# Joined rest rows in a cross-attention's maxima, and gate and up projections with the weights as the moving operand

## What was changed

In the cross-attention the rests of all four rounds share one tile of 128 rows (its matmul accumulates over four operands), which comes right after the three full tiles of round 0; there are 39 pieces instead of 42. GpSimd makes the joined operand in one operation ahead of the masked queries of rounds 1 to 3. Round 0's maxima are transposed after 11 pieces, and the first tile waits for them and for those of the joined rest. The remaining pieces are spread at three for four tiles, and the tiles use three banks of PSUM up to tile 33 instead of 27. The denominators of rounds 0 to 2 are gathered on VectorE and go through one matmul. Gate and up hold the tokens stationary and move the weights, 384 and 304 columns at a time; the normalisation becomes one factor per token, applied by ScalarE and VectorE; the product is transposed in six tiles and masked for the two experts. Some semaphores are shared by layers 2 and 3.

```diff
-WIDE1 = 27
+WIDE1 = 33
 REST_SLOT = 2 * QUADS - 1
 MAX_ROW = 3 * CHD1
 FULL1 = QUADS * S // P
 REST1 = QUADS * S - FULL1 * P
-ROWS1 = [(0, u) for u in range(FULL1 + 1)] + [(None, FULL1)] + [(r, u) for r in range(1, ROUNDS) for u in range(FULL1)]
+ROWS1 = [(0, u) for u in range(FULL1)] + [(None, FULL1)] + [(r, u) for r in range(1, ROUNDS) for u in range(FULL1)]
 PIECES1 = NP * len(ROWS1)
-LAST1 = [NP * (FULL1 + 1) - 1] + [NP * (FULL1 + 2 + r * FULL1) - 1 for r in range(1, ROUNDS)]
+FIRST1 = [0] + [FULL1 + 1 + (r - 1) * FULL1 for r in range(1, ROUNDS)]
+LAST1 = [NP * (first + FULL1) - 1 for first in FIRST1]
+DEN_ROW = [HQ // 2 + r if r < ROUNDS // 2 else r - ROUNDS // 2 for r in range(ROUNDS)]
...
-GU = [[0, 1, 2], [3, 4], [5]]
+GU_TILES = 3
+GU = [(0, GU_TILES * P), (GU_TILES * P, FF1)]
...
-            return min(PIECES1, AHEAD1 + t + 1 + min(1, max(t, 0) // 4))
+            return min(PIECES1, AHEAD1 + NP * (t // STEP1) + min(NP, t % STEP1 + 1))
...
-                    pe.wait_ge(b["q_p"], 1 + 2 * ROUNDS)
+                    pe.wait_ge(b["q_p"], 4)
                     for q in range(1, ROUNDS):
                         pe.wait_ge(load[f"kst{q}"], 16 * 3 * QUADS)
+                elif r is not None and r > 0 and u == 0 and j == 0:
+                    pe.wait_ge(b["q_p"], 4 + r)
                 wait(pe, b["smax"], n - NP + 1)
                 if r is None:
-                    for q in range(1, ROUNDS):
-                        last = pe.matmul(ps[0:HQ * (ROUNDS - 1), j, 0:k1 - k0], qrest[:, q - 1, :], kst[:, q, k0:k1],
-                                         start=q == 1, stop=q == ROUNDS - 1)
+                    for q in range(ROUNDS):
+                        last = pe.matmul(ps[:, j, 0:k1 - k0], qrest[:, q, :], kst[:, q, k0:k1],
+                                         start=q == 0, stop=q == ROUNDS - 1)
                 else:
-                    c0, c1 = u * P, min((u + 1) * P, QUADS * S)
-                    last = pe.matmul(ps[0:c1 - c0, j, 0:k1 - k0], qf[:, r, c0:c1], kst[:, r, k0:k1], start=True, stop=True)
+                    last = pe.matmul(ps[:, j, 0:k1 - k0], qf[:, r, u * P:(u + 1) * P], kst[:, r, k0:k1],
+                                     start=True, stop=True)
...
-                neg1_rows(0 if r == 0 else FULL1 + 2 + (r - 1) * FULL1, FULL1 + 1 if r == 0 else FULL1)
+                neg1_rows(FIRST1[r], FULL1)
...
-                    pe.wait_ge(b["q_z"], 3 if r == 0 else r + 4)
+                    pe.wait_ge(b["q_z"], r + 4)
...
-            def den1(r):
-
-                pe.wait_ge(b["pv_cp"], r + 1)
-                pe.matmul(ps[:, 7, 0:S], densel[:, r, :], csum[:, r, :], start=r == 0, stop=r == ROUNDS - 1)\
-                  .then_inc(b["den_mm"], 1)
+            def den1(last):
+
+                if not last:
+                    pe.wait_ge(b["u_ok"], 2 * (ROUNDS - 1))
+                    pe.matmul(ps[:, 7, 0:S], densel[:, 0, :], dens, start=True, stop=False)
+                else:
+                    pe.wait_ge(b["pv_cp"], ROUNDS)
+                    pe.matmul(ps[:, 7, 0:S], densel[:, 1, :], csum[:, ROUNDS - 1, :], start=False, stop=True)\
+                      .then_inc(b["den_mm"], 1)
 
             keep_warm(3, 3)
             cv_tile(2)
-            for n in range(CHUNKS):
+            for n in range(LAST1[0] + 1):
                 s1_piece(n)
                 keep_warm(1, 3)
-            for n in range(CHUNKS, AHEAD1 - 1):
+            s1_piece(LAST1[0] + 1)
+            neg1(0)
+            for n in range(LAST1[0] + 2, AHEAD1 - 1):
                 s1_piece(n)
-            neg1(0)
+            neg1_rest()
             s1_piece(AHEAD1 - 1)
             for p_ in range(STEPS1 + 1):
                 if p_ < STEPS1:
@@ -812,17 +828,14 @@
                         st1_tile(t)
                         for n in pieces1(t):
                             s1_piece(n)
-                        if i == STEP1 - 2 and p_ == 0:
-                            neg1_rest()
                         if i == STEP1 - 2 and p_ in NEG_STEP:
                             neg1(NEG_STEP[p_])
                 if p_ > 0:
                     for t in range(STEP1 * (p_ - 1), STEP1 * p_):
                         pv1_tile(t)
                 if p_ == STEPS1 - 2:
-                    for r in range(ROUNDS - 1):
-                        den1(r)
-            den1(ROUNDS - 1)
+                    den1(False)
+            den1(True)
...
-            var(4)
+            token_var(4)
             keep_warm(2, 5)
             pe.wait_ge(xe_l, 4)
             pe.wait_ge(load["gu"], 64)
 
-            def gu_batch(i):
-                for g in range(2):
-                    for m in GU[i]:
-                        rows = min(P, FF1 - m * P)
-                        k = (m - GU[i][0]) * S
-                        last = dense(ps[0:rows, 2 * i + g, k:k + S],
-                                     [(wgu[:, g, e, c, m * P:m * P + rows], xe[:, e, c, :])
-                                      for e in range(2) for c in range(C)])
-                    last.then_inc(mm["gu"], 1)
-
-            def down_batch(i):
-                pe.wait_ge(gu_v, i + 1)
-                for c in GU[i]:
-                    rows = min(P, FF1 - c * P)
-                    for m in range(C):
-                        for e in range(2):
-                            last = pe.matmul(ps[:, 6 + m, 0:S], wdown[0:rows, e, c, m * P:(m + 1) * P],
-                                             hexp[0:rows, e, c, :], start=c == 0 and e == 0,
-                                             stop=c == FC1 - 1 and e == 1)
+            def gu_product(h, g):
+                n0, n1 = GU[h]
+                for n, (e, c) in enumerate([(e, c) for e in range(2) for c in range(C)]):
+                    last = pe.matmul(ps[0:S, 2 * h + g, 0:n1 - n0], xe[:, e, c, :], wgu[:, g, e, c, n0:n1],
+                                     start=n == 0, stop=n == 2 * C - 1)
+                last.then_inc(mm["gu"], 1)
+
+            def gu_transposes(h):
+                pe.wait_ge(gu_h, h + 1)
+                for i in range(GU_TILES):
+                    c = GU_TILES * h + i
+                    last = pe.transpose(ps[:, 4 + h, i * S:(i + 1) * S], hprod[:, c * P:(c + 1) * P], ident[0:S, 0:S])
+                last.then_inc(gu_t, 1)
+
+            def down_tile(c):
+                rows = min(P, FF1 - c * P)
+                if c % GU_TILES == 0:
+                    pe.wait_ge(gu_v, c // GU_TILES + 1)
+                for m in range(C):
+                    for e in range(2):
+                        last = pe.matmul(ps[:, 6 + m, 0:S], wdown[0:rows, e, c, m * P:(m + 1) * P],
+                                         hexp[0:rows, e, c, :], start=c == 0 and e == 0,
+                                         stop=c == FC1 - 1 and e == 1)
                 return last
 
-            for i in range(len(GU)):
-                gu_batch(i)
+            gu_product(0, 0)
+            gu_product(0, 1)
+            gu_product(1, 0)
+            gu_transposes(0)
+            gu_product(1, 1)
             pe.wait_ge(load["down"], 64)
-            for i in range(len(GU)):
-                last = down_batch(i)
+            for c in range(FC1):
+                last = down_tile(c)
+                if c == 0:
+                    gu_transposes(1)
             last.then_inc(mm["dn"], 1)
...
-            norm(4, ACT.Silu)
-            for i, ms in enumerate(GU):
-                rows = min(P, FF1 - ms[0] * P)
-                act.wait_ge(gu_h, i + 1)
-                act.activation(gsilu[0:rows, ms[0]:ms[-1] + 1, :], gsilu[0:rows, ms[0]:ms[-1] + 1, :], ACT.Silu)\
-                   .then_inc(gu_silu, 1)
+            norm(4, ACT.Silu, token=1)
+            act.wait_ge(tok_ok, 2)
+            for h, (n0, n1) in enumerate(GU):
+                act.wait_ge(mm["gu"], 2 * h + 1)
+                act.activation(gsilu[:, n0:n1], ps[0:S, 2 * h, 0:n1 - n0], ACT.Silu, scale=rtok[0:S, 1:2]).then_inc(gu_silu, 1)
...
-                rows = HQ * (ROUNDS - 1) if r is None else REST1 if u == FULL1 else P
                 dve.wait_ge(b["s_mm"], n + 1)
-                dve.tensor_reduce(negmin3[0:rows, slot1(n), j:j + 1], ps[0:rows, j, 0:k1 - k0], AX.X, ALU.max)\
+                dve.tensor_reduce(negmin3[:, slot1(n), j:j + 1], ps[:, j, 0:k1 - k0], AX.X, ALU.max)\
                    .then_inc(b["smax"], 1)
                 if r is None and j == NP - 1:
                     dve.wait_ge(b["smax"], n + 1)
-                    dve.tensor_reduce(negs[0:rows, FULL1 + 1, MAX_ROW:MAX_ROW + 1], negmin3[0:rows, REST_SLOT, :], AX.X, ALU.max,
+                    dve.tensor_reduce(negs[:, FULL1, MAX_ROW:MAX_ROW + 1], negmin3[:, REST_SLOT, :], AX.X, ALU.max,
                                       negate=True).then_inc(b["nmax"], 1)
                 if n in LAST1:
-                    first, count = n // NP - u, u + 1
+                    first, count = FIRST1[r], FULL1
                     if r == 0:
```

(131 more changed lines are left out.)

2 lines of the change are left out of this document (removed).

## What the kernel has to compute

```python
ci = rms_norm(hidden_states, ln_post_cross_w)
cq = heads(ci @ cq_w, NH, CHD)                 # 16 heads x 8
ck, cv = jnp.split(encoder_outputs @ ckv_w, 2, axis=-1)
cctx = sdpa(cq, heads(ck, NH, CHD), heads(cv, NH, CHD), causal=False)
hidden_states = hidden_states + cctx @ cdense_w
mi = rms_norm(hidden_states, ln_post_attn_w)
v_out = jax.nn.silu(mi @ v_gate) * (mi @ v_up) @ v_down
l_out = jax.nn.silu(mi @ l_gate) * (mi @ l_up) @ l_down
hidden_states = hidden_states + jnp.where(vm, v_out, l_out)
```

## Baseline

| what | value |
|---|---|
| time, median of 3 | 230.4 us (229.96 to 231.38) |
| profiled execution | 229.52 us |
| its span, slowest core | 227.5 us |
| busy: TensorE, VectorE, ScalarE, GpSimd | 212.0, 130.7, 123.0, 32.3 us |
| granted TensorE clock | 0.998 of full speed |
| chain that ended last, by engine | TensorE 67%, VectorE 14%, ScalarE 5%, DMA 5%, GpSimd 3% |

### Its profile

The page is one execution under the profiler, slowest core; times in us unless marked ns, Lnnn a source line. Parts: engine busy times, 40 slices in busy tenths (PEclk is TensorE's granted clock), DMA queues, the critical chain, the costliest instruction groups (busy, mean ns, idle before and its releaser), DMA issues.

```text
span 227.5 us, 4359 instructions; the slowest of 8 cores (225.4 to 227.5 us)
## 1 busy us (share of the span) xinstructions
PE 212.0 (93%) x1691; PEld 173.6 (76%) x1691; DVE 130.7 (57%) x335; ACT 123.0 (54%) x277; POOL 32.3 (14%) x48
## 2 busy tenths in 40 slices
PE   7698989999999999999999999999999799989991
PEld 6695678879978968898996686567777599848581
DVE  0367976668669657414238749899920536054543
ACT  3372775637659955714456761266688523136663
POOL 3016920020000420093000008300000000000000
PEclk9999999999999999999999999999999999999999
DMA  5972599960000000013344433990000000000000
GB/s 81 315 184 59 189 338 353 321 235 1 3 0 0 0 3 0 17 51 52 67 67 72 66 67 83 327 323 23 3 3 4 0 0 4 0 0 3 0 0 18
DMA packets 9238, 18.95 MB, mean 83 GB/s; under 512 B 1946, under 2 KB 6402, under 8 KB 8706
## 3 DMA queue, kind: packets, MB, share of 16 engines
q1 hardware_dynamic: 9218, 18.68, 28.9%
HBM read 16.35 MB, written 0.10 MB: 72 GB/s over the span
## 4 chain that ended last, share of the span: by engine, by line
PE 67%; DVE 14%; DMA 5%; ACT 5%; POOL 3%; issue 2%; SPq 1%; DVEq 0%; POOLq 0%; ACTq 0%
PE ps L524 10%; PE ps L432 8%; PE ps L501 7%; PE ps L510 7%; DMA ident<-in_ident 5%; PE ps L789 4%; PE ps L775 4%; DVE wide L1297 3%; PE ps L917 3%; PE ps L855 3%; PE ps L742 2%; PE ps L607 2%; PE ps L584 2%; PE ps L615 2%; DVE negmin L1430 2%
## 5 line engine op out<-in xcount | busy, mean ns | idle before, releaser
L524 PE MATMUL ps<-pt,split 128*128 128x384 f32 (+5 forms) x144 | 35.9, 362 | 0.8 <-DVE pt L1318 0.8
L1031 ACT ACTIVATE pt<-ps 128x384 fp32r<-128x384 f32 (+5 forms) x48 | 23.6, 501 | 22.3 <-PE ps L510 22.1
L1318 DVE TENSOR_TENSOR pt<-ps,pt 128x384 fp32r<-128x384 f32 (+5 forms) x48 | 27.1, 570 | 11.7 <-ACT pt L1031 11.4
L501 PE MATMUL ps<-split,qr 128*128 128x512 f32 (+3 forms) x117 | 32.2, 400 | 1.5 <-DVE negmin L1297 1.5
L1138 ACT ACTIVATE wide<-ps 128x400 f32<-128x400 f32 (+1 forms) x48 | 21.0, 505 | 16.2 <-PE ps L775 15.9
L1297 DVE CUSTOM_DVE_ANT_0 wide<-ps,bias 128x512 f32<-128x512 f32 (+3 forms) x39 | 24.6, 653 | 7.5 <-PE ps L501 6.2
L524 PEld LDWEIGHTS ps<-pt,split 128*128 128x128 f32 (+1 forms) x144 | 24.0, 189 | 4.6 <-DVE pt L1318 2.4
L510 PE MATMUL ps<-ident,wide 128*128 128x128 f32 (+1 forms) x156 | 25.0, 273 | 0.7 <-ACT wide L1024 0.7
L1430 DVE TENSOR_REDUCE negmin<-ps 128x1 f32<-128x512 f32 (+5 forms) x42 | 24.9, 647 | 0.9 <-PE ps L742 0.8
L501 PEld LDWEIGHTS ps<-split,qr 128*128 128x128 f32 (+1 forms) x117 | 19.7, 185 | 5.2 <-issue 2.8
L510 PEld LDWEIGHTS ps<-ident,wide 128*128 128x128 f32 (+1 forms) x156 | 19.3, 137 | 5.3 <-issue 1.4
(11 more groups left out here) (225 smaller groups left out, 327.9 us busy)
## 6 DMA issues: line engine op xcount, KB each, us to landing
early<-in_gu SPq DMA_DIRECT2D x4, 688.0 KB, 8.4
early<-in_w SPq DMA_DIRECT2D x2, 1024.0 KB, 13.6
wqkv<-in_qkv SPq DMA_DIRECT2D x2, 768.0 KB, 15.8
split<-bias SPq DMA_DIRECT2D x32, 45.1 KB
early<-in_down SPq DMA_DIRECT2D x2, 640.0 KB, 11.2
early<-in_wq SPq DMA_DIRECT2D x1, 1024.0 KB, 7.9
early<-in_wo SPq DMA_DIRECT2D x1, 1024.0 KB, 11.3
wgate<-in_wgate SPq DMA_DIRECT2D x2, 512.0 KB, 10.5
```

Of the source, the lines that this page charges most:

```text
L501: last = pe.matmul(dst, w[:, col:col + m], v[:, k0:k1], start=i == 0, stop=i == 2)
L524: last = pe.matmul(ps[:, 6, 0:w], lh[0:kr, c, :], rh[0:kr, tt % RING, 0:w], start=c == 0 and i == 0, stop=c == CHUNKS - 1 and i == 2)
L1031: act.activation(pthi[0:kr, tt % RING, 0:w], ps[0:kr, 3 + tt % RING, 0:w], ACT.Copy).then_inc(a["pt_hi"], 1)
L1318: dve.tensor_tensor(ptlo[0:kr, tt % RING, 0:w], ps[0:kr, 3 + tt % RING, 0:w], pthi[0:kr, tt % RING, 0:w].bitcast(FP32), ALU.subtract).then ...
```

## Measured

Faster: a run takes 1.3% less time than it did.

The changed kernel takes 227.36 us (median of 4 runs, 226.78 to 227.88) against 230.18 us for the kernel before beside it (229.84 to 231.38). The ratio is 0.9868, with a 95% interval of 0.9824 to 0.9912. The profiled execution took 226.78 us, its longest span is 225.0 us against 227.5 us, and the granted clock is 0.992 to 0.997 against 0.992 to 0.999. The ratios leave out three executions of the experiments (234.52, 236.04 and 245.99 us) in which one die of the chip ran slower, and so a ratio can differ a little from that of the two medians beside it.

The account below looks back on a forecast made before the run. TensorE or VectorE was taken to set both touched stretches. Cross-attention's about 2.5 us and gate and up's about 0.6 us made about 3 us off 230.4: 227.4 us, range 225.4 to 229.3.

Parts of the forecast that it names:

- The tile stretch: Cross-attention behind the first tile: 2.1 us less, from fewer matmuls, less TensorE waiting and fewer denominator passes.
- The waiting term: Cross-attention behind the first tile: pieces at three for four tiles leave TensorE alone as limit, about 0.9 us less waiting.
- the matmuls and denominators: Cross-attention: three fewer pieces save 0.7 us of TensorE matmuls; denominators falling from six passes to two save 0.5 us.
- The start: Cross-attention before the first tile: GpSimd's masking (2.48 us) leaves the chain of waits, counted as only 0.4 us gained.
- still 13 maxima in all: Cross-attention before the first tile: needing the joined rest's maxima too leaves the count at 13; gain held to 0.4 us.
- Gate and up: Layer's gate and up products: 32 passes over 11,008 columns take 9.2 to 10.0 us against 10.41; sum about 0.6 us gained.
- the token form of the variance: Normalisation for gate and up: one factor per token takes off about 0.3 us.
- transpositions: Behind gate and up: six transpositions of the product add some 0.5 us.
- silu, product and transposition would stand open before the down projection: Between gate and up and down: serial work left uncovered, 1.5 us lost; part of the slower case, chance 0.05.
- The forecast's way to slower: Rest pieces and first tile wait for stacked keys, 2 us; serial work before down, 1.5 us; 232.8 us, chance 0.05.

## Afterwards

### Why the prediction was right, and where its steps were not

The prediction said 227.4 us, and 227.36 us was measured. The main cause of the gain is the cross-attention's tile stretch, from the first tile of the second score product to ScalarE's last copy of the sums: 30.66 us before, 28.82 us after, on every core to 0.06 us. Gate and up give 0.88 us more, and the start, from the first piece to the first tile, takes 0.47 us back. With the cross-attention changed alone the ratio was 0.9922, with gate and up alone 0.9953; their product, 0.9875, is the measured 0.9868 to 0.001. So the direction, the size and the places of the gain hold. The terms, one by one:

1. **The tile stretch** was forecast to lose 2.1 us: 0.7 us of matmuls, 0.9 us of TensorE's waits for VectorE, 0.5 us of denominators. It lost 1.84 us. The mechanism is shown: with the pieces spaced as before, four for four tiles, and the banks and additions that go with it, the stretch was 29.32 us, TensorE's weight loads waited 3.1 us for VectorE instead of 2.0 us, and VectorE was idle 1.0 us instead of 3.8 us ahead of its maxima. The waiting term was mis-sized: the spacing gave 0.50 us net, not 0.9 us, because it made a new wait. VectorE, with nothing in hand, took three fresh maxima (1.79 us) before it added those which the next round's first tile needs (0.46 us), and TensorE stood. With this addition moved ahead of two of the three maxima the stretch was 28.26 us, 0.56 us less. The rest of the gain, 1.34 us, is near the 1.2 us forecast for the matmuls and denominators; the latter fell from 0.84 to 0.40 us.

2. **The start** was forecast to gain 0.4 us, since GpSimd's 2.48 us of masking would leave the chain of waits. It left the chain, and yet the start grew from 9.37 to 9.84 us, a miss of 0.87 us. The masking had cost little: beside it VectorE took twelve maxima without a pause, TensorE stood 0.28 us for GpSimd, and VectorE then stood 0.45 us for TensorE. That last wait did go. The step that failed is the count of what the first tile now needs, "still 13 maxima in all", which priced VectorE's maxima alone. The prediction had itself put four matmuls in each piece of the joined rest and moved them ahead of the first tile, but gave them no cost there. Four matmuls take TensorE about 0.9 us a piece where VectorE needs 0.65 us, so VectorE stood 0.38 us for them. With three matmuls a piece the start was 9.44 us, so 0.40 us of the miss is the fourth matmul. The other 0.47 us goes for the most part to two operations of VectorE that the count left out, the reduction (0.16 us) and the addition (0.20 us) of the joined rest's maxima ahead of the first tile; that share is read from the trace, and no run removes them. That TensorE stands at the transposition of round 0's maxima was not the cause: with the transposition behind the rest pieces, the twelve matmuls ran in one row of 2.87 us and the start was 10.01 us.

3. **Gate and up** were forecast at 0.6 us and gave 0.88 us. The passes took 9.26 us for 11,008 columns, 0.84 ns a column, at the low end of the 9.2 to 10.0 us that the score matmul of layer 2 had suggested (1.87 us for 2,048 columns with one latency in it). The other terms: the token form of the variance 0.69 to 0.51 us (forecast as 0.3 us less, it gave 0.18 us), the warming matmuls behind it +0.09 us, transpositions +0.57 us, the down projection 5.71 to 5.52 us; together with 10.41 to 9.26 us that is -0.86 us. The fear that silu, product and transposition would stand open before the down projection did not come true: the chain goes through TensorE alone.

4. **What made the old form slow** is shown inside the kernel before. Its 96 passes (each float32 matmul is two) all move 100 token columns, 80 of them over 128 columns of weights and the last 16, where the inner width ends, over 48:

```profile
L432 PE MATMUL ps<-xe,early 128*128 128x100 f32 x80 | 9.1, 275 | 0.0
L432 PE MATMUL ps<-xe,early 128*48 128x100 f32 x16 | 1.6, 251 | 0.0
```

From the start of one pass to the next it took 111 ns with 128 columns of weights and 88 ns with 48, on every core, and 0.84 ns a moving column would give 84 ns. So with full blocks the limit was the load of the weights ahead of each pass, and not the moving columns. By the Trainium skill, "TensorE: Matmul & The Clock Gate", section "LDWEIGHTS (loading the stationary operand)", a load takes about its columns divided by 1.2 in ns, 107 ns for 128; the trace agrees to within 4% with 111 ns a pass. With the tokens stationary a pass of 384 columns takes 0.32 us and hides its load.

5. **The rivals.** The forecast's way to slower was a wait for the stacked keys of rounds 1 to 3 and an open serial part before the down projection. Neither shows in the chain of waits after. The joined rest did become the cost of the start, but by its own matmuls and not by its keys. (The price of that way, 232.8 us, was added up wrongly: 230.4 us with 2 and 1.5 us lost and half of a gain of 3 us kept is 232.4 us.)

Two misses of 0.9 us (the start) and 0.3 us (the tile stretch) against the gain and one of 0.3 us for it leave 2.25 us by the stages where 3 us were forecast; the medians differ by 2.8 us, with an interval from 2.0 to 4.1 us (0.0088 and 0.0176 of 230.18 us). That the predicted time was met to 0.04 us is therefore luck, of misses that cancel in part and of the runs: the kernel before itself took 230.18 us where the prediction had started from 230.4. The difference between 2.25 and 2.8 us lies inside the interval. No stage behind the first piece shows it; ahead of the first piece the cores of one execution differ by 2 us, more than this difference, and whether it arose there stays open.

### What to carry to other kernels

When two engines are in step, taking work from one saves only until the other, or the order between them, becomes the limit: look at what the freed engine must do next for the others, and put that ahead of its fresh work. Packing four small leftovers into one tile saves reductions, but each still costs its own accumulating matmul; count both engines for the stretch in which the packed tile stands, its own small reduction and addition with them, above all if it moves ahead of the first use. And a long entry in a chain of waits need not be a long wait: see how long the other engines stood beside it (here 2.48 us of masking and 0.28 us of standing). Where many short matmuls each bring a full set of weights, compare the time of the load with that of the moving columns, and swap the operands if the load is the longer.

### What the runs showed of the hardware that was not expected

The stages repeat to some hundredths of a microsecond over eight cores and over kernels that share the stage (28.81 to 28.84 us for the tile stretch in every kernel that leaves it alone), while the medians of the whole kernel before were 230.18, 229.4 and 228.95 us in three sets of runs. For effects of half a microsecond the stage of a trace told theories apart where ratios with intervals of about 0.5% did not.

A float32 matmul pass of 304 or 384 moving columns costs 0.84 ns a column (9.26 us for 11,008), and each float32 matmul of this kernel has two passes: 1.68 ns a column in all. With 100 moving columns the width of the stationary block decides: 111 ns a pass for 128 columns of weights, 88 ns for 48. A tile's matmul of 400 columns on operands rounded for single-pass use follows the one before it after about 0.18 us, 0.45 ns a column.
